# Second pass of a gated-attention and routed-experts block: scaled rows on another engine, routing work reordered, weights loaded at other times

## The diff under test

The rows that are centred for the residual (`xn_s`) and for the experts (`x2h`) are scaled by ScalarE with a bias of minus mean times scale in place of VectorE. The logits of three late macro tiles are kept in buffers of their own and ranked after the first token list is made, the last three among the gate's tiles. `places` is split into a part for experts and a part for tokens, which stand in different tiles for GATE_A, GATE_B and UP_A. The arena is laid out so that the gate's experts 1, 2 and 4 are loaded before the end of the second pass.

```diff
@@ SyncE
             load_expert(0, w_gate)
+            load_expert(1, w_gate)
...
-            expert_landed(0)
+            load_expert(2, w_gate)
+            load_expert(4, w_gate)
+            sp.wait_ge(w_landed.sem, w_landed.landed(3))
+            sp.sem_inc(w_ready.sem, 3)
             sp.wait_ge(proj_mm.sem, proj_mm.after(2 * M - 1))
             sp.wait_ge(proj_used.sem, proj_used.after(2 * M - 1))
-            with sp.Fori(1, E) as e:
+            sp.wait_ge(turned_mm.sem, 1)
+            load_expert(3, w_gate)
+            sp.wait_ge(w_landed.sem, w_landed.landed(4))
+            sp.sem_inc(w_ready.sem, 2)
+            for e in range(5, E):
                 load_expert(e, w_gate)
                 expert_landed(e)
@@ ScalarE
+            def xn_out(m):
+                act.wait_ge(x1_ready.sem, x1_ready.room(m))
+                for s in range(SUB):
+                    t = m * SUB + s
+                    ins = act.activation(xn_s[:, s, :], x_tile(t), ACT.Identity, bias=shift[:, ds(t, 1)],
+                                         scale=rstd[:, ds(t, 1)])
+                ins.then_inc(xn_ready.sem, 1)
+            def x2_root(m):
                 act.wait_ge(root4_asked.sem, root4_asked.after(m))
                 act.activation(root4[:, :], root4_in[:, :], ACT.Sqrt).then_inc(root4_made.sem, 1)
+            def x2_out(m):
+                act.wait_ge(rstd4_made.sem, rstd4_made.after(m))
+                act.wait_ge(x2t_mm.sem, x2t_mm.room(m))
+                act.wait_ge(x2_stored.sem, x2_stored.sent(m))
+                for s in range(SUB):
+                    ins = act.activation(x2h[:, s, :], x_tile(m * SUB + s), ACT.Identity, bias=shift4[:, s:s + 1],
+                                         scale=rstd4[:, s:s + 1])
+                ins.then_inc(x2_ready.sem, 1)
...
-            with act.Fori(0, M - 1) as m:
+            xn_out(0)
+            with act.Fori(0, M - 2) as m:
+                xn_out(m + 1)
+                x2_root(m)
                 x2_out(m)
                 x2_turned(m, (6, 7))
+            xn_out(M - 1)
...
+            x2_root(M - 2)
+            x2_out(M - 2)
             turned(0)
-            x2_out(M - 1)
+            x2_root(M - 1)
...
                 if r is GATE and s == 1:
+                    x2_turned(M - 2, (1, 3))
+                    x2_out(M - 1)
+                if r is GATE and s == 3:
                     x2_turned(M - 1, (1, 3))
@@ TensorE
             project(M - 1)
-            turn_x2(M - 2, 6, 7)
             open_table(GATE_A, 3, 0)
-            add_to_table(GATE_A, 0, 3, 0)
-            add_to_table(GATE_A, 1, 3, 0)
-            logits(M - 2, 6)
-            add_to_table(GATE_A, 2, 3, 0)
-            add_to_table(GATE_A, 3, 3, 0)
+            for b in range(BATCHES):
+                add_to_table(GATE_A, b, 3, 0)
...
                 product(g)
                 if s == 1:
+                    turn_x2(M - 2, 1, 3)
+                if s == 2:
+                    logits(M - 2, 1)
+                if s == 3:
                     turn_x2(M - 1, 1, 3)
-                if s == 2:
+                if s == 4:
                     logits(M - 1, 1)
-                if s == 4:
+                if s == 7:
                     ranks(GATE_B, 3, 0)
...
@@ VectorE: mixed_out no longer has centred(xn_s, m, rstd), normalise no longer writes x2h
-            def mixed_out(m, b, turn):
-                dve.wait_ge(x1_ready.sem, x1_ready.room(m))
-                centred(xn_s, m, rstd).then_inc(xn_ready.sem, 1)
+            def mixed_out(m, b, turn, beside={}):
...
+                    if c in beside:
+                        beside[c]()
...
@@ VectorE, end of the second pass
             mixed_out(M - 2, 0, M // 2 - 1)
-            take_logits(M - 4, 6)
+            take_logits(M - 4, 6, lg_late[0])
             take_ranks(GATE_A, 7, 0)
             normalise(M - 3)
-            projected(M - 2)
-            top_of_macro(M - 4)
-            places(GATE_A)
-            mixed_out(M - 1, 1, M // 2 - 1)
-            take_logits(M - 3, 6)
-            normalise(M - 2)
+            projected_half(M - 2, 0)
+            places_of_experts(GATE_A)
+            projected_half(M - 2, 1)
+            mixed_out(M - 1, 1, M // 2 - 1, {0: lambda: places_of_tokens(GATE_A)})
+            take_logits(M - 3, 6, lg_late[1])
             one_hots(GATE_A, 0)
             one_hots(GATE_A, 1)
-            projected(M - 1)
+            projected_half(M - 1, 0)
             one_hots(GATE_A, 2)
             one_hots(GATE_A, 3)
+            projected_half(M - 1, 1)
             experts(GATE_A)
             close_table(GATE_A, 3, 0)
-            top_of_macro(M - 3)
-            take_logits(M - 2, 6)
-            top_of_macro(M - 2)
+            normalise(M - 2)
             normalise(M - 1)
+            top_of_macro(M - 4, lg_late[0])
@@ VectorE, among the gate's tiles
                 copied(GATE.base + s)
+                if s == 1:
+                    top_of_macro(M - 3, lg_late[1])
                 if s == 2:
+                    take_logits(M - 2, 1, lg_late[2])
+                if s == 3:
+                    top_of_macro(M - 2, lg_late[2])
+                if s == 4:
                     take_logits(M - 1, 1)
+                if s == 5:
                     top_of_macro(M - 1)
+                if s == 6:
                     occupancy(GATE_B)
-                if s == 4:
+                if s == 7:
                     take_ranks(GATE_B, 3, 0)
-                if s == 5:
-                    places(GATE_B)
+                    places_of_experts(GATE_B)
+                if s == 8:
+                    places_of_tokens(GATE_B)
...
-                if s == 16:
+                if s == 17:
                     take_ranks(UP_A, 3, 0)
                     occupancy(UP_B)
-                    places(UP_A)
+                    places_of_experts(UP_A)
                 if s == 18:
+                    places_of_tokens(UP_A)
+                if s == 19:
                     take_ranks(UP_B, 3, 2 * WORDS_E)
```

More of the change, by code:

```diff
@@ L208, in block_kernel @@
         mv = sb("mv", [P, T // 4, 2])
-        root4_in, root4, rstd4, corr4 = (sb(n, [P, SUB]) for n in ("root4_in", "root4", "rstd4", "corr4"))
+        root4_in, root4, rstd4, corr4, shift4 = (sb(n, [P, SUB]) for n in ("root4_in", "root4", "rstd4", "corr4",
+                                                                           "shift4"))
+        shift = sb("shift", [P, T])
         g_col, b_col = sb("g_col", [P, KD]), sb("b_col", [P, KD])
@@ L223, in block_kernel @@
         lg = sb("lg", [P, SUB, 2, E])
+        lg_late = [sb(f"lg_late{n}", [P, SUB, 2, E]) for n in range(3)]
         mx = sb("mx", [P, SUB, 2, 8])
@@ L269, in block_kernel @@
         assert used[0] >= SLAB
+        bias_oh = cut(G, BUCKETS)
+        assert used[0] >= 2 * SLAB
+        attn_t = cut(T, P)
+        linq_t = cut(TOK)
+        assert used[0] == 6 * SLAB
         wqk_sb = cut(KD, P)
@@ L275, in block_kernel @@
         buckets = cut(G)
-        bias_oh = cut(G, BUCKETS)
         bias_t = cut(P)
-        attn_t = cut(T, P)
-        linq_t = cut(TOK)
         v_st = [cut(SUB, HID) for _ in range(2)]
@@ L353, in block_kernel @@
         xn_ready, x1_ready = sig("xn_ready"), sig("x1_ready", 1)
-        root4_asked, root4_made = sig("root4_asked"), sig("root4_made")
+        root4_asked, root4_made, rstd4_made = sig("root4_asked"), sig("root4_made"), sig("rstd4_made")
+        shift_made = sig("shift_made")
         x2_ready, x2t_mm, x2t_ready = sig("x2_ready"), sig("x2t_mm", 1), sig("x2t_ready", 1)
@@ L742, in _, with x_tile @@
             two_macros(M // 2 - 1)
-            def x2_out(m):
+            def x_tile(t):
+                return x_sb[:, ds(t, 1), :].rearrange("p a d -> p (a d)")
+            def xn_out(m):
[6 more added lines that the diff above has]
+            def x2_root(m):
                 act.wait_ge(root4_asked.sem, root4_asked.after(m))
                 act.activation(root4[:, :], root4_in[:, :], ACT.Sqrt).then_inc(root4_made.sem, 1)
+            def x2_out(m):
[6 more added lines that the diff above has]
+                ins.then_inc(x2_ready.sem, 1)
                 act.wait_ge(x2_ready.sem, x2_ready.after(m))
@@ L756, in x2_turned @@
                 ins.then_inc(x2t_ready.sem, 1)
-            with act.Fori(0, M - 1) as m:
+            act.wait_ge(shift_made.sem, shift_made.after(0))
+            xn_out(0)
+            with act.Fori(0, M - 2) as m:
+                xn_out(m + 1)
+                x2_root(m)
                 x2_out(m)
                 x2_turned(m, (6, 7))
+            xn_out(M - 1)
             def turned(g):
@@ L1108, in _ @@
                 turn(g + 1)
-                if s == 1:
-                    pe.wait_ge(lg_ready.sem, lg_ready.after(M - 2))
                 product(g)
                 if s == 1:
+                    turn_x2(M - 2, 1, 3)
+                if s == 2:
+                    logits(M - 2, 1)
+                if s == 3:
```

(91 more changed lines are left out.)

## The computation

```python
x = x + attn(layernorm(x))          # attn has a layernorm of its own
x = x + ffn(layernorm(x))

def attn(x):                         # per token, groups of 64
    normed = layernorm(x) * g + b
    v, gate = split(silu(normed @ W_h + b_h))
    quad_q, lin_q, quad_k, lin_k = silu(normed @ W_qk + b_qk) * gamma[h] + beta[h]
    quad = relu(quad_q @ quad_k.T / 64 + bias) ** 2 @ v      # inside a group
    lin = lin_q @ (lin_k.T @ v / 4096)                       # over all tokens
    return (gate * (quad + lin)) @ W_out + b_out + x

def moe_linear(x, router_w, expert_w):                       # K = 2 of E = 8
    vals, idx = top_k(x @ router_w.T, 2)
    p = softmax(vals)
    return sum(p[:, k] * (x @ expert_w[idx[:, k]].T) for k in range(2))

def ffn(x):
    inter = silu(moe_linear(x, router_gate, w_gate)) * moe_linear(x, router_up, w_up)   # 256 -> 1024
    return moe_linear(inter, router_down, w_down)                                       # 1024 -> 256
```

## Baseline

| | |
|---|---|
| median of 3 runs | 1388.41 us (1387.96 to 1391.33) |
| profiled execution, its own time | 1396.59 us |
| profiled execution, its span | 1394.8 us |
| TensorE products busy | 1265.1 us (91%) |
| VectorE busy | 609.6 us (44%) |
| ScalarE busy | 450.4 us (32%) |
| GpSimd busy | 471.7 us (34%) |
| chain that ended last | TensorE 65%, DMA 10%, VectorE 9%, issue 6%, GpSimd 6%, ScalarE 3% |

### One profiled run, no edit

How to read it: one execution, slowest core, us unless ns; L and a number is a source line. 1 busy time by engine, 2 the same in 40 slices (tenths; PEclk the granted TensorE clock), 3 DMA queues, 4 the chain that set the end, 5 groups by cost and what they waited for, 6 DMA issues and landing times.

```text
span 1394.8 us, 18626 instructions
## 1 busy us (share of the span) xinstructions
PE 1265.1 (91%) x5412; PEld 822.0 (59%) x5412; DVE 609.6 (44%) x1595; ACT 450.4 (32%) x767; POOL 471.7 (34%) x459
## 2 busy tenths in 40 slices
PE   4999999995999999999999799997788889999993
PEld 2445557884444444444444355553678778888882
DVE  5445335779465731111111265555456562112323
ACT  2343321110222232222222355552455532222322
POOL 2000012322222222222222455641677633444440
PEclk9999999997999999999999899998899999999997
DMA  6222364423744457676555799998999954575545
GB/s 214 91 90 90 130 248 165 151 91 113 267 150 151 167 201 241 211 269 207 185 174 188 249 387 369 391 346 298 401 379 382 357 186 119 155 266 177 185 154 196
DMA packets 93010, 306.49 MB, mean 220 GB/s; under 512 B 13536, under 2 KB 26720, under 8 KB 85760
## 3 DMA queue, kind: packets, MB, share of 16 engines
q0 software_dynamic: 38880, 132.28, 27.0%
q1 hardware_dynamic: 27680, 93.02, 18.5%
q10 hardware_dynamic: 26368, 80.12, 15.9%
HBM read 179.68 MB, written 125.70 MB: 219 GB/s over the span
## 4 chain that ended last, share of the span: by engine, by line
PE 65%; DMA 10%; DVE 9%; issue 6%; POOL 6%; ACT 3%; ACTq 0%; DVEq 0%; POOLq 0%; SPq 0%
PE bank L1069 39%; DMA arena<-sorted,pos_up 8%; PE bank L1044 5%; PE bank L959 4%; POOL arena L630 4%; PE bank L893 4%; PE bank L887 3%; PE bank L915 2%; PE bank L948 2%; PE bank L945 2%; DVE arena L1667 1%; ACT arena L802 1%; PE bank L881 1%; POOL y_d L636 1%; PE bank L868 1%
## 5 line engine op out<-in xcount | busy, mean ns | idle before, releaser
L1069 PE MATMUL bank<-arena 128*128 x2272 | 790.2, 494 | 8.6 <-ACT arena L769 6.1
L1069 PEld LDWEIGHTS bank<-arena 128*128 128x128 f32 x2272 | 420.6, 194 | 238.5 <-issue 211.7
L619 POOL DMA_INDIRECT arena<-x_d,ids x142 | 139.9, 986 | 343.0 <-PE bank L1044 323.6
L1620 DVE COPY arena<-bank 128x512 f32<-128x512 f32 x136 | 93.8, 691 | 302.8 <-PE bank L1069 252.1
L789 ACT ACTIVATE arena<-bank 128x512 f32<-128x512 f32 x142 | 84.5, 595 | 253.9 <-PE bank L1069 220.7
L769 ACT ACTIVATE arena<-bank 128x256 f32<-128x256 f32 (+1 forms) x213 | 96.8, 455 | 192.0 <-DVE arena L1620 106.4
L1044 PEld LDWEIGHTS bank<-ident,arena 128*128 128x128 f32 x852 | 107.4, 147 | 76.0 <-issue 66.6
L1044 PE MATMUL bank<-ident,arena 128*128 128x128 f32 x852 | 132.4, 279 | 16.0 <-DMA arena<-x_d,ids 9.2
L636 POOL DMA_INDIRECT y_d<-arena,slots x71 | 75.5, 1064 | 140.9 <-ACT arena L784 137.5
L1708 DVE COPY arena<-bank 128x512 f32<-128x512 f32 x63 | 43.6, 692 | 156.9 <-PE bank L1044 156.2
L613 POOL DMA_INDIRECT arena<-inter_d,ids x71 | 70.3, 989 | 57.8 <-DVE slots L1570 36.8
(11 more groups left out here) (218 smaller groups left out, 1221.0 us busy)
## 6 DMA issues: line engine op xcount, KB each, us to landing
sorted<-arena ACTq DMA_DIRECT2D x142, 512.0 KB, 3.0
inter_d<-arena SPq DMA_DIRECT2D x32, 512.0 KB, 6.5
gate_d<-arena SPq DMA_DIRECT2D x8, 1024.0 KB, 3.8
v_d<-arena SPq DMA_DIRECT2D x8, 1024.0 KB, 3.8
arena<-gate_d SPq DMA_DIRECT2D x8, 1024.0 KB, 4.8
arena<-v_d SPq DMA_DIRECT2D x8, 1024.0 KB, 6.8
arena<-in_w_gate SPq DMA_DIRECT2D x8, 1024.0 KB, 5.9
arena<-in_w_up SPq DMA_DIRECT2D x8, 1024.0 KB, 6.0
```

Of the source, the lines that this page charges most:

```text
L619: pool.indirect_dma_start(rows_in[b], None, x2_d[0:known, :], indexed(ids[r][:, s:s + 1]))\
L1069: ins = pe.matmul(bank[4 + 2 * (g % 2) + h][:, 0:w], rows_t[g % 2][:, k * P:(k + 1) * P], w_sb[:, ds(e * SLAB + (k * width + h * w), w)], ...
L1620: dve.tensor_copy(y_s[g % 2][:, 512:1024], bank[5 + 2 * (g % 2)][:, :]).then_inc(out_half.sem, 1)
```

## On the chip

The edit hardly moved the run time (-0.37%).

| | before | changed |
|---|---|---|
| median of 20 runs | 1390.45 us (1387.82 to 1399.46) | 1385.47 us (1380.66 to 1393.95) |
| profiled execution, its own time | 1396.59 us | 1385.09 us |
| its span | 1394.8 us | 1383.2 us |
| VectorE busy | 609.6 us | 594.8 us |
| ScalarE busy | 450.4 us | 489.7 us |

The ratio is 0.9963, 95% interval 0.9947 to 0.9979: faster by 5.0 us, 2.9 to 7.4 by the interval. The two traces differ by 11.6 us, more than the medians, because the traced execution of before was 6 us over its median.

What follows compares the result with a forecast made beforehand. TensorE was taken to bound the second pass's loop and what follows the pass. Gains of 1 to 2, 9 and 8.6 us, less 2.6, summed to about 16.5 us, giving 1372 us, range 1364 to 1381.

Steps and rivals of the forecast that it cites:

- the 9 us at the end of the second pass: End of second pass: 10.5 us leaves VectorE's queue, token list about 8 us earlier, first expert product 9 us earlier.
- The 8.6 us from the stalls: Gate's tiles: places in two parts remove two stalls and two lowered-clock products, 2.62 + 2.41 + 2 x 1.79 us.
- The 2.6 us of cost: Between the products: transposes and logits of one more macro tile now stand there, costing about 2.6 us.
- The 1 to 2 us at the start: Second pass: centred copies moved to ScalarE give nothing inside the loop, at most 1 to 2 us at its start.
- The way to a slower kernel: Eight macro tiles: ScalarE delivers normalised rows late, TensorE waits some 3 us each, 1396 us; slower by over 0.3%: chance 0.06.

Runs made afterwards that it cites:

- a second measurement: The changed kernel, no edit, timed again in 8 runs beside the kernel before: median 1383.91 us against 1392.85, ratio 0.994 (0.9911 to 0.9969).

## Looking back

### Why the prediction was wrong

The forecast was 16.5 us of gain: 1 to 2 at the start of the second pass, 9 at its end, 8.6 from two stalls among the gate's tiles, less 2.6 for work moved between the tiles. Measured were 5.0 us (2.9 to 7.4) over 20 runs, and 8.9 us between the medians of a second measurement (ratio 0.994, 0.9911 to 0.9969), both times above the predicted range of 1364 to 1381 us. The direction was right, the size 1.9 to 3.3 times too large.

**The step that failed is the 9 us at the end of the second pass.** From the last logits that TensorE computes ahead of the last projection to the first expert product the kernel took 33.9 and 34.2 us before, and 30.1 and 29.8 after: 4.1 us of gain. The prediction summed the blocks that leave VectorE's queue at their durations, 10.5 us, and reckoned the list of token rows 8 us earlier; behind the logits it came 25.1 us before and 22.9 after, 2.2 us. From the list to the first product the way did shrink, from 8.9 to 7.2 us, somewhat more than the 1 us that was forecast. The main cause is that the rearranged queue put VectorE instructions beside GpSimd's additions, which held them. A comparison of 0.28 us took 1.47, a shift of 0.18 took 2.38, a cast of 0.17 took 1.87, 5.1 us together, each up to the end of an addition of 2.35 us. The kernel before had one such hold, of 2.15 us, on a one-hot; the new ones that count are the first two, 3.4 us. These two stood ahead of three gatings that the last projection waits for. TensorE idled 2.26 us, the granted clock was 0.50 of full speed, the lower of its levels of 1.2 and 2.4 GHz, over the first 3.5 us of the projection and 0.70 over the whole, and the projection took 10.08 us where 7.15 is its time at full clock; the list then waited for it, since the third one-hot needs a buffer that is freed by a table product behind the projection.

Two runs show this. With the additions of the last two macro tiles cut to a few elements, the three instructions took 0.28, 0.18 and 0.17 us, the projection 7.15 us, and the list came 15.9 us behind the logits. With nothing left out, and only the tokens' part of the places moved behind all four gatings, the projection again took 7.15 us at a granted clock of 1.00, the first product came 24.9 us behind the logits, 9.1 us sooner than before, and the median was 1378.97 us beside 1383.91 for the changed kernel, with overlapping ranges. So the 9 us up to the first product were there, and the order of one block lost 5 of them; about 1 us of these 5 is lost again in that run, as its first product took 6.45 us where the changed kernel's took 5.57.

The Trainium skill's GPSIMD Engine Reference, Key points, states that GpSimd shares its SBUF interfaces with VectorE and contends with instructions that have two SBUF inputs or run in a two-port mode. The Trainium skill's Trainium Architecture — The Big Picture, What this means for kernel authors, calls it an exclusive lock and no split of bandwidth. The trace agrees: the comparison, with both inputs in SBUF, was held to the addition's end, and the gating of 0.69 us, with one input in PSUM, was not. The shift and the cast, with one SBUF input each, were held too; whether they ran in a two-port mode no run here shows.

**The 8.6 us from the stalls nearly held.** With the two-part places alone in the kernel before, the time fell by 6.5 us (ratio 0.9953, 0.9936 to 0.9969), and the stretch over both stalls fell from 62.8 and 60.4 us in two executions to 53.9, and to 54.3 in the changed kernel. The forecast took both stalls from one trace, where a product at lowered clock (5.39 us) followed each; in a second trace of the same kernel the second was followed by one of 3.70 us, and the first wait was 1.90 us in place of 2.62. So 2.4 us of the term are not there in every execution.

**The 2.6 us of cost held:** the first six tiles of the gate took 2.2 us longer. **The 1 to 2 us at the start did not show:** two executions of the kernel before reached the last logits at 316.80 and 314.79 us, and the changed kernel at 315.03 and 314.70.

**The way to a slower kernel, rows that ScalarE delivers late in every macro tile, did not happen.** ScalarE's added work cost the loop nothing: in 108 us of it TensorE is busy 106.43 us with and without the change. At the end of the pass alone ScalarE delays: it scales four rows before it copies the first gathered tile, and TensorE waits 1.09 us for the copies, where it waited 0.48 us before its first product in the kernel before.

By the traces the terms measured (end of the pass, added work between the tiles, stalls) make 4.1 - 2.2 + 6.1 to 8.5 = 8.0 to 10.4 us. The first measurement, 5.0 us (2.9 to 7.4), is under that, the second, 8.9 us, inside. Whether the later stretch in which the DMA engines are full (busy share 0.98) gives some of it back is open: it took 335.7 and 341.6 us in two executions before and 340.5 and 342.4 after, and this scatter is as large as the question.

### What to carry to other kernels

Before a VectorE block is moved, see what GpSimd does at its new place: here instructions with two SBUF inputs, and some with one, were held to the end of a GpSimd addition of 2.35 us, and what stood behind them in the queue waited too. Put first the instructions that another engine waits for, here the gatings, which read PSUM and were not held, and the holdable ones behind them. Take a stall's worth from two traces, and compare executions by stretches between the same two events rather than by times from the start.

### What the runs showed of the hardware

A VectorE instruction beside a GpSimd addition was not slowed in proportion to its own length: a shift of 32 elements a partition took 2.38 us in place of 0.18, up to 0.03 us after the addition's end. A delay the other way shows once: in the kernel before, the addition that began within 0.01 us of a one-hot of 0.48 us took 2.68 us, in both executions traced, where the others of the second pass took 2.35 to 2.37. A short idle time cost TensorE more than itself: behind 2.26 us of waiting the projection took 10.08 us, and behind 4.52 us in the kernel before 8.91, against 7.15 with no wait; the longer wait was followed by the shorter product, so the loss can't be read from the length of the wait. Among the gate's tiles of the kernel before a product behind 2.41 us of waiting took 5.39 us in one execution, and behind 2.42 us its usual time at full clock, 3.70 us, in another. And the kernel before, executed twice, took 335.7 and 341.6 us for the stretch in which the DMA engines are full (busy share 0.98).
